# A graph network layer: order of work at the start of its three sparse products

### What is the reference?

```python
xn = _layernorm(x, axis=-1)                     # x: (6250, 256), 100000 edges
x = x + gnn(xn) + mix(xn) 
x = x + moe_ffn(_layernorm(x, axis=-1))         # 16 experts, the best two

# gnn: Chebyshev recurrence, three sparse products, 6250 + 100000 entries
def spmm(v):
    return jax.ops.segment_sum(Lvals[:, None] * v[col], row, num_segments=num_nodes)
Tx_1 = spmm(x);  Tx_2 = 2.0 * spmm(Tx_1) - Tx_0;  ...
out = x @ weight[0] + Tx_1 @ weight[1] + Tx_2 @ weight[2] + Tx_3 @ weight[3] + bias

# mix: linear attention, then a feed-forward part
msg = jnp.einsum('nlhd,nhdv,nlh->nlhv', Q, KV, Z) * L
msg = _layernorm(msg.reshape(N, L, C) @ Wm, g1, b1)
h = jax.nn.relu(jnp.concatenate([x, msg], axis=-1) @ W1) @ W2
msg = _layernorm(h, g2, b2);  return x + msg
```

### What does the change do?

In `product_block` SP issues the load of the first adjacency tile ahead of everything else, then the first activations, then the weights, and the second adjacency tile last. VectorE and ScalarE split the rows first and do the statistics (k = 1, 2) after that; `extras`, which tests a count of overflow chunks, comes on VectorE after both and for k = 0 ahead of the folding of two attention matrices. In the turn of tile 0 TensorE does all 21 dense tiles, then the gathered chunks, and only then the attention part (k = 0, but its query matmul stays first) or the feed-forward part (k = 1, 2), and the waits for weights and for the normalized tile move behind the chunks. For k = 0 VectorE makes the one-hot matrices of tile 0 ahead of its queries. In `phases`, which orders the turns of `first_block`, two turns (26 and 27) are taken out of the hardware loop and written out.

```diff
@@ phases
     turn(HALF, 1, False)
-    with eng.Fori(HALF // 2 + 1, NT // 2 - 1) as it:
+    for t in range(HALF + 1, HALF + 3):
+        turn(t, t % 2, False)
+    with eng.Fori(HALF // 2 + 2, NT // 2 - 1) as it:
@@ product_block, SP (the definitions of the load helpers move up with it)
+                load_adj(0, 0)
+                if k:
+                    load_m(k - 1)
+                    load_xt(k - 1, 0)
+                if k == 0:
+                    for h in range(2):
+                        load_xt(h, h)
+                if k == 2:
+                    load_h2(0)
                 if k == 0:
                     sp.dma_start(wq[:, :, :], kpc(v["wq"])).then_inc(w, 16)
...
-                if k:
-                    load_m(k - 1)
-                    load_xt(k - 1, 0)
-                if k == 0:
-                    for h in range(2):
-                        load_xt(h, h)
-                if k == 2:
-                    load_h2(0)
-                for h in range(2):
-                    load_adj(h, h)
+                load_adj(1, 1)
                 sp.wait_ge(S["extras_done"], 1)
@@ product_block, ScalarE
-                if k:
-                    var_ = var if k == 1 else h2_var
-                    act.wait_ge(S["var_ready"], 1)
-                    act.activation(var_[:, :], var_[:, :], ACT.Sqrt).then_inc(S["rooted"], 1)
-
...
                 middle(KD - 1)
+                if k:
+                    var_ = var if k == 1 else h2_var
+                    act.wait_ge(S["var_ready"], 1)
+                    act.activation(var_[:, :], var_[:, :], ACT.Sqrt).then_inc(S["rooted"], 1)
@@ product_block, VectorE
+                for j in range(KD):
+                    dve.wait_ge(S["p0"], j + 1)
+                    wait_past(dve, S["p3"], j - RING + 1)
+                    dve.scalar_tensor_tensor(rest[:, j % RING, :], cur[:, j, :], dinv[:, j:j + 1], parts_[:, j, 0, :],
+                                             ALU.mult, ALU.subtract).then_inc(S["p1"], 1)
+                    if j:
+                        last_part(j - 1)
+                last_part(KD - 1)
+                dve.wait_ge(S["p3"], KD)
                 if k:
                     if k == 1:
                         norm_stats(dve, s, stats, mean[:, :], var[:, :], rstd[:, :], S["var_ready"], S["rooted"])
...
-                for j in range(KD):
...
-                dve.wait_ge(S["p3"], KD)
+                extras(dve, mybir.EngineType.DVE, group)
+
                 if k == 0:
                     for m in range(CK):
...
-                extras(dve, mybir.EngineType.DVE, group)
@@ VectorE's turn
                     if k == 0:
-                        queries(t)
-                        make_hot(t)
+                        if isinstance(t, int) and t == 0:
+                            make_hot(t)
+                            queries(t)
+                        else:
+                            queries(t)
+                            make_hot(t)
                         weigh(t)
@@ TensorE, turn0
-                    dense(t, h, 0, 7)
+                    first = isinstance(t, int) and t == 0
+                    dense(t, h, 0, KD if first else 7)
+                    if first:
+                        gathered(t, h)
                     pe.wait_ge(S["qdone"], t + 1)
...
                     ins.then_inc(S["den"], 1)
-                    dense(t, h, 7, KD)
+                    if not first:
+                        dense(t, h, 7, KD)
...
-                    gathered(t, h)
+                    if not first:
+                        gathered(t, h)
@@ TensorE, fed_dense
+                    first = isinstance(t, int) and t == 0
+                    if first:
+                        dense(t, h, 0, KD)
+                        gathered(t, h)
+                        pe.wait_ge(S["l3_in"], 64)
+                        if k == 2:
+                            pe.wait_ge(S["w_in"], 64)
                     pe.wait_ge(S["norm"], i + 1)
                     wait_past(pe, S["ntc"], i * 2)
                     turned(bank[0], t_row).then_inc(S["nt"], 1)
-                    dense(t, h, 0, 7)
+                    if not first:
+                        dense(t, h, 0, 7)
... (the pieces 7 to 14 and 14 to KD likewise)
@@ TensorE, turn1, turn2 and the end
                 def turn1(t, h, i):
                     fed_dense(t, h, i)
-                    gathered(t, h)
+                    if past(t, 1):
+                        gathered(t, h)
...
-                pe.wait_ge(S["w_in"] if k != 1 else S["l3_in"], 64 if k else 32)
-                if k == 2:
-                    pe.wait_ge(S["l3_in"], 64)
+                if k == 0:
+                    pe.wait_ge(S["w_in"], 32)
                 halves(pe, (turn0, turn1, turn2)[k])
```

More of the change, by code:

```diff
@@ L1235, in _ @@
                 every = lambda a: a.rearrange("(a n) -> a n", a=1).to_broadcast([P, C])
-                if k == 0:
-                    sp.dma_start(wq[:, :, :], kpc(v["wq"])).then_inc(w, 16)
-                    sp.dma_start(wm[:, :, :], kpc(v["wm"])).then_inc(w, 16)
-                if k:
[L1240 to L1244, removed]
-                if k == 2:
[L1246 to L1249, removed]
                 def load_adj(t, h):
@@ L1286, in _ @@
                     load_h2(0)
-                for h in range(2):
-                    load_adj(h, h)
+                if k == 0:
+                    sp.dma_start(wq[:, :, :], kpc(v["wq"])).then_inc(w, 16)
+                    sp.dma_start(wm[:, :, :], kpc(v["wm"])).then_inc(w, 16)
+                if k:
+                    with nc.allow_non_contiguous_dma(reason="256 values, once"):
+                        sp.dma_start(g1c[:, :], v["g1"].rearrange("(k p) -> p k", p=P)).then_inc(S["l3_in"], 16)
+                        sp.dma_start(b1c[:, :], v["b1"].rearrange("(k p) -> p k", p=P)).then_inc(S["l3_in"], 16)
+                    sp.dma_start(w1[:, :, :], kpc(v["w1"])).then_inc(S["l3_in"], 16)
+                    sp.dma_start(w2[:, :, :], kpc(v["w2"])).then_inc(S["l3_in"], 16)
+                if k == 2:
+                    sp.dma_start(gain[:, :], every(v["g2"])).then_inc(w, 16)
+                    sp.dma_start(bias[:, :], every(v["gnn_b"])).then_inc(w, 16)
+                    sp.dma_start(x_row[:, :], every(v["b2"])).then_inc(w, 16)
+                    sp.dma_start(wgate[:, :, :], kpc(v["gate_w"])).then_inc(w, 16)
+                load_adj(1, 1)
                 sp.wait_ge(S["extras_done"], 1)
@@ L1706, in fed_dense @@
                     ins.then_inc(S["h"], 1)
-                    dense(t, h, 7, 14)
+                    if not first:
+                        dense(t, h, 7, 14)
                     pe.wait_ge(S["hc"], i + 1)
@@ L1710, in fed_dense @@
                     times(bank[2][:, 0:C], lambda c: t_hid[:, c, :], lambda c: w2[:, c, :], FK).then_inc(S["o"], 1)
-                    dense(t, h, 14, KD)
+                    if not first:
+                        dense(t, h, 14, KD)
                 def turn1(t, h, i):
                     fed_dense(t, h, i)
-                    gathered(t, h)
+                    if past(t, 1):
+                        gathered(t, h)
                 def turn_x(t):
@@ L1730, in turn2 @@
                         turn_x(t - 1)
-                    gathered(t, h)
-                    if past(t, 1):
+                        gathered(t, h)
                         gate(t - 1)
```

### What does the profiler show before the change?

One profiled execution on the slowest core, in us unless ns is written; L12 is line 12 of the kernel. 1 busy time (PEld: TensorE's weight loads), 2 busy tenths in 40 slices (PEclk: granted clock), 3 DMA queues, 4 the chain that ended last, 5 costly groups with the idle time before them and its releaser, 6 DMA issues. The chain is left out here.

```text
span 3464.0 us, 64791 instructions
## 1 busy us (share of the span) xinstructions
PE 3089.5 (89%) x22229; PEld 2668.6 (77%) x22229; DVE 1662.2 (48%) x3387; ACT 886.1 (26%) x2342; POOL 1805.4 (52%) x1764
## 2 busy tenths in 40 slices
PE   1846999979999999799999995999999995899985
PEld 1734665569999988698888885999999984799974
DVE  7887995554444444322222223444333337345446
ACT  4436557720000001200000002111111116233333
POOL 1001000067777775677777773666666653455550
PEclk9999999989999999899999997999999997999997
DMA  0032334555666564555555553555555532833336
GB/s 12 1 98 96 140 140 188 209 170 186 191 188 190 187 190 145 167 176 175 174 174 182 174 176 115 160 161 160 161 160 161 160 119 75 275 108 108 106 94 224
DMA packets 270545, 526.08 MB, mean 152 GB/s; under 512 B 45786, under 2 KB 173038, under 8 KB 270404
## 3 DMA queue, kind: packets, MB, share of 16 engines
q1 hardware_dynamic: 173524, 288.17, 24.6%
q0 software_dynamic: 81472, 222.21, 20.9%
q10 hardware_dynamic: 15408, 14.03, 1.9%
HBM read 407.87 MB, written 116.37 MB: 151 GB/s over the span
## 5 line engine op out<-in xcount | busy, mean ns | idle before, releaser
L1346 POOL DMA_INDIRECT prod_rows<-u_rows,cols x1470 | 1503.4, 1023 | 1053.5 <-issue 879.5
L1650 PE MATMUL bank<-prod_parts,prod_adj 128*128 128x256 bf16 x9261 | 1063.7, 273 | 4.1 <-DMA prod_adj<-adjacency 4.1
L1650 PEld LDWEIGHTS bank<-prod_parts,prod_adj 128*128 128x128 bf16 x9261 | 908.8, 98 | 118.5 <-DMA prod_adj<-adjacency 4.9
L1659 PE MATMUL bank<-prod_rows,prod_hot 128*128 128x256 f32 x2940 | 658.8, 379 | 0.0
L1659 PEld LDWEIGHTS bank<-prod_rows,prod_hot 128*128 128x128 f32 x2940 | 551.0, 190 | 71.4
L1553 DVE SCALAR_TENSOR_TENSOR rows_a<-bank,back,prod_term 128x256 f32 (+1 forms) x98 | 47.4, 484 | 544.6 <-PE bank L1659 544.6
L1553 DVE SCALAR_TENSOR_TENSOR rows_b<-bank,back,prod_term 128x256 f32 (+1 forms) x49 | 23.7, 484 | 524.3 <-PE bank L1659 524.3
L1459 DVE TENSOR_TENSOR prod_hot<-locs,iota 128x1280 f32<-128x1280 f32 (+1 forms) x147 | 218.2, 1485 | 8.0 <-issue 5.3
L2158 PEld LDWEIGHTS bank<-expert_col,expert_w_tile 128*128 128x128 f32 x1696 | 199.6, 194 | 6.7 <-issue 4.1
L2158 PE MATMUL bank<-expert_col,expert_w_tile 128*128 128x128 f32 x1696 | 200.4, 277 | 2.7 <-DVE expert_w_tile L2112 2.0
L2167 PE MATMUL bank<-expert_w,expert_hid_t 128*128 x848 | 200.8, 380 | 0.0
(11 more groups left out here) (410 smaller groups left out, 3939.8 us busy)
## 6 DMA issues: line engine op xcount, KB each, us to landing
prod_adj<-adjacency SPq DMA_DIRECT2D x147, 672.0 KB, 4.2
adjacency<-first_made SPq DMA_DIRECT2D x49, 672.0 KB, 3.0
prod_rows<-u_rows,cols POOLq DMA_INDIRECT x1470
expert_w<-in_L_ffn_w SPq DMA_DIRECT2D x32, 512.0 KB, 7.3
expert_b<-in_L_ffn_b ACTq DMA_DIRECT2D x106, 128.0 KB, 3.8
term_rows<-first_t_term SPq DMA_DIRECT2D x49, 256.0 KB, 2.0
prod_t_col<-xt_rows SPq DMA_DIRECT2D x98, 128.0 KB
prod_term<-term_rows SPq DMA_DIRECT2D x98, 128.0 KB, 2.3
```

The lines of the kernel that those rows point to most:

```text
L1346: pool.indirect_dma_start(rows[:, t % 2, i, :], None, u_d[k], bass.IndirectOffsetOnAxis(ap=cols[:, t * WIN + i:t * WIN + i + 1], axis=0)). ...
L1650: ins = pe.matmul(bank[6 + h][:, 0:C], adj[:, h, j * P:(j + 1) * P], parts_[:, j, m, :], start=j == 0 and m == 0, stop=False)
L1659: ins = pe.matmul(bank[6 + h][:, 0:C], hot[:, i, :], rows[:, h, i, :], start=False, stop=i == WIN - 1)
```

### How fast was the old version?

| what | before |
|---|---|
| time, median of 3 (lowest to highest) | 3468.36 us (3467.06 to 3470.2) |
| profiled execution: its time | 3465.7 us |
| its span | 3464.0 us |
| PE busy | 3089.5 us (89%) |
| DVE busy | 1662.2 us (48%) |
| ACT busy | 886.1 us (26%) |
| POOL busy | 1805.4 us (52%) |
| dense matmuls (L1650) | 1063.7 us, 9261 of 273 ns |
| gathered matmuls (L1659) | 658.8 us, 2940 of 379 ns |
| mean granted clock | 0.97 |

### What did the forecast say?

The prediction took TensorE as the limit in steady turns, so only product starts could move: 5 + 11.5 - 5 = 11.5 us won, 3457 us. It expected 3449 to 3466 us in 8 of 10 cases.

### What happened to the run time?

The edit hardly moved the run time (-0.42%).

| | before | after |
|---|---|---|
| median of the runs (lowest to highest) | 3467.71 us (3465.05 to 3470.20) | 3452.75 us (3452.54 to 3454.18) |
| profiled execution: its time, its span | 3465.7, 3464.0 us | 3454.18, 3452.5 us |
| ratio, 95% interval | | 0.9958 (0.9941 to 0.9975) |
| PE, DVE, ACT, POOL busy | 3089.5, 1662.2, 886.1, 1805.4 us | 3096.3, 1662.2, 874.9, 1804.1 us |
| mean granted clock | 0.97 | 0.974 |

A forecast was written before the change was run, and what follows sets the result against it.

The forecast's parts named there:

- Steady turns don't move, starts pass to the end: All three products: TensorE limits the unchanged steady turns; only starts move, passing to the end because each product ends at a barrier.
- Second product, 5 us forecast: Start of second product: the 7.38 us transfer wait leaves the path; second tile starts at 1425.5 instead of 1430.32, 5 us won.
- Third product, 11.5 us forecast: Start of third product: wait was 11.35 us; from 2107, one-hots at 2130, second tile at 2145 instead of 2156.69, 11.5 us won.
- First product, 5 us of loss forecast: Start of first product: count test delays folding some 2 us, denominators' chain (2.8 us) has no dense work over it; 5 us lost.
- The two written-out turns of the first block, put at nothing: First block's two unrolled turns: no gain, as TensorE hardly waits there.
- The other side: Product starts: first loses 8 us, low clock in feed-forward parts eats gains, longer code costs fetching; 3477 us, no separate chance given.
- longer straight code: Part of the 3477 us rival: at each product's start, fetching longer straight code costs some us; no separate chance given.
- The sum: Whole kernel: second, third and first product together, 5 + 11.5 - 5 = 11.5 us won, giving 3457 us.

### Why was the prediction right, and what it mis-sized?

**The main cause.** The kernel became faster because VectorE and ScalarE no longer finish the statistics, wait for the normalized tile's transfer and only then split the rows that all of TensorE's dense tiles need. With that one move alone the kernel took 3449.99 us against 3468.48 before, and the second and third product became 7.36 and 12.61 us shorter; in the changed kernel they are 7.36 and 13.43 us shorter, so all the rest of the change adds 0.00 and 0.82 us there. The new order of the loads alone gave 3466.47 us, no measurable difference. The changed kernel with TensorE's old first turn put back took 3455.57 us, and with the old order of loads put back 3457.06 us.

**Steady turns don't move, starts pass to the end.** This step of the forecast held. The second tile's start moved by 7.36 and 13.42 us against the end of the product before, and the products' lengths changed by the same amounts.

**Second product, 5 us forecast.** It gained 7.36. The forecast added up the split, the statistics with the one-hot matrices that pick the gathered rows, and TensorE's work from there to the second tile. The start of the split was put about 6.4 us behind the product before (it was 6.30), its length at 15.8 us (16.0), the statistics and the one-hot matrices at some 9 us; in the changed kernel these were ready at 1414.8 us, 30.2 us behind the product before, against 31 forecast. The term that was mis-sized is the one behind it, TensorE's gathered chunks and feed-forward part: estimated at 15.5 us without a row for it, measured at 13.7 (1414.79 to 1428.49). Only the gathered matmuls ran partly at the low clock (6.04 us where a steady turn takes 4.48), and the feed-forward part behind them was at the full clock.

**Third product, 11.5 us forecast.** It gained 13.43, for the same reasons: the one-hot matrices were ready 0.9 us sooner than the sum had them, and TensorE needed 14.1 us from there, not 15.5. The forecast calls it the same sum as for the second product, but that sum (24.5 us from the start of the split) leads from 2107 to 2131.5 us and not to 2130, and to 10 us won. It comes to 2130 only with a shorter idle time at the test of a count, which was 1.45 us there in the kernel before and which the forecast doesn't state.

**First product, 5 us of loss forecast.** It lost 5.8. VectorE's test of a count of overflow chunks stood 1.75 us ahead of its folding of two attention matrices, where 2 were assumed. TensorE's wait for the attention's denominators, which no dense work covers any more, was 2.84 us where 2.8 were assumed. What the sum left open is the clock: behind that wait 4 matmuls took 2.07 us where they take 1.03 at the full clock, and the next 8 took 1.70 where they take 1.05, at a granted clock of 0.53. The dense tiles ahead of them ran some 0.7 us faster than before, which takes a part of that back. With the first product's old order put back its trace gave 5.4 us back, but the median only 1.6, with runs from 3447.66 to 3451.65 us.

**The two written-out turns of the first block, put at nothing.** No run contradicts that. The first block's last matmuls begin between 688.98 and 690.64 us in the four kernels with the old loop and between 689.26 and 690.19 us in the four with the written-out turns, though ScalarE saves nine loads of its table, 11.5 us of its time. The changed kernel with the loop put back took 3456.21 us; its ratio to the kernel before, 0.9962 (0.9948 to 0.9976), isn't told from that of the changed kernel, 0.9958.

**The other side.** The forecast's strongest rival had the first product lose 8 us and the low clock eat most of the gain, 3477 us. The low clock is there, but it cost about 2 us a product and not the gain, and it fell on the gathered matmuls: the feed-forward part behind them ran at a granted clock of 1.00. It also had longer straight code cost each start some us. That isn't seen: the split started 6.30 us behind the product before in the changed kernel and 6.31 us in the kernel with nothing but the split moved.

**The sum.** 5 + 11.5 - 5 = 11.5 us was forecast, and the products gave 7.36 + 13.43 - 5.80 = 15.0. The medians differ by 15.0 as well, but that the two agree isn't shown to be more than luck: the spans of the two profiled executions differ by only 11.5 us, since the stretch behind the products took 614.5 us in one and 618.2 in the other. The forecast gave this stretch no term. No code of it differs, and yet it took 613.9 to 614.5 us in the three kernels with TensorE's old program for the products and 616.5 to 619.5 us in the five others. The written-out turns aren't the main cause, as it took 616.95 us without them. A part is the clock: behind the same wait of 17.75 us, eight matmuls of the gate ran longer at the low clock, and VectorE's wait for them was 3.54 to 3.73 us in the three and 4.23 to 4.55 us in the five. That every kernel falls on its side speaks against mere chance; what sets the clock off, and where the rest of the growth comes from, stays open.

### What carries over to other kernels?

When an engine runs its program in order, ask what stands ahead of the work that everybody else needs, and what that waits for: here small statistics and one transfer held 16 us of splitting, and moving them behind it was worth 18.5 us alone (runs from 3446.31 to 3456.10 us), where the whole change gave 15.0. Test each part of a bundle alone. The new order of loads won 4.5 us in one product and lost 4.0 in the next while the split still stood behind the weights, and the new order in the first product, which had no such wait to lose, cost it 5.8 us: TensorE's filler work was moved away from a wait that then stood bare for 2.84 us, and the test of a count was put ahead of work that TensorE needs.

### What did the runs show of the hardware that was not expected?

A wait of TensorE costs more than its length. Behind the 7.45 us wait for the one-hots, the same 20 gathered matmuls took 6.04 us in the changed kernel and 7.21 us in the changed kernel with its first product put back. With the old order of loads put back they took 7.60 us, behind a wait of only 2.88 us that followed 63 matmuls at a low clock (9.32 us in place of 7.04). Where nothing was waited for, they took 4.48. So kernels whose first turns do the same work in the same order differ by 0.6 to 1.5 us in a product with the state of the clock.

A late burst can get a part of its lateness back: with the old order of loads put back, the dense matmuls of the third product ended so late that the gathered ones followed without a gap, and these ran 2 us faster than in the changed kernel. They had started 3.1 us later, so the product still ended 1.15 us later.

Behind VectorE's test of a count there was an idle time that nothing in the profile released, of 3.40 us in the second product and 1.47 us in the third, with the same instructions; before the change they were 3.85 and 1.45 us. Over all eight kernels it was 3.31 to 3.85 us in the second and 1.44 to 1.47 us in the third, so it comes with the place and not by chance.

A load of ScalarE's table took 1.28 us, and writing two turns out of a hardware loop made it 2 such loads in place of 11 at one line of the first block. ScalarE was busy 11.2 us less, and the first block ended no sooner than in the kernels with the loop.
